# Attention's last product as three fp32r products, with q and M split high and low

**Profile.** One profiled execution on the slowest core, in us unless ns is written; L12 is line 12 of the kernel. 1 busy time (PEld: TensorE's weight loads), 2 busy tenths in 40 slices (PEclk: granted clock), 3 DMA queues, 4 the chain that ended last, 5 costly groups with the idle time before them and its releaser, 6 DMA issues.

```text
span 616.5 us, 10218 instructions
## 1 busy us (share of the span) xinstructions
PE 589.8 (96%) x3285; PEld 497.9 (81%) x3285; DVE 522.0 (85%) x1164; ACT 403.9 (66%) x619; POOL 374.9 (61%) x361
## 2 busy tenths in 40 slices
PE   4999999999999999999999999999999999999985
PEld 4787889788897879878797788978899687987875
DVE  2779889798888989898897988979798888989697
ACT  2777656839767577766768487674877667685641
POOL 5556655765655766557557566557575576566644
PEclk9999999999999999999999999999999999999998
DMA  8003001500022000500004000230004000020001
GB/s 275 28 2 132 6 2 43 162 2 0 1 109 97 0 0 25 163 16 0 0 34 170 0 0 0 82 123 0 0 0 176 28 0 0 34 102 1 1 1 70
DMA packets 11461, 29.02 MB, mean 47 GB/s; under 512 B 2592, under 2 KB 4272, under 8 KB 11440
## 3 DMA queue, kind: packets, MB, share of 16 engines
q1 hardware_dynamic: 10960, 28.35, 13.4%
q10 hardware_dynamic: 480, 0.41, 0.2%
HBM read 20.37 MB, written 8.39 MB: 47 GB/s over the span
## 4 chain that ended last, share of the span: by engine, by line
PE 71%; issue 9%; POOL 8%; DVE 6%; ACT 4%; DMA 1%; POOLq 0%; SPq 0%; DVEq 0%; ACTq 0%
PE bank L1478 19%; PE bank L1484 9%; PE bank L1605 8%; PE bank L1594 7%; PE bank L1649 6%; PE bank L1616 4%; PE bank L1551 4%; POOL gl L262 3%; PE bank L1570 3%; PE bank L1561 2%; PE bank L1578 2%; PE bank L1538 2%; PE bank L1471 2%; ACT L630 1%; POOL hTl L267 1%
## 5 line engine op out<-in xcount | busy, mean ns | idle before, releaser
L262 POOL TENSOR_TENSOR gl<-fw,gh 128x512 fp32r<-128x512 f32 x80 | 103.4, 1308 | 48.7 <-ACT gh L635 30.0
L620 ACT ACTIVATE fw<-bank,b1c 128x512 f32<-128x512 f32 x96 | 62.2, 685 | 61.8 <-PE bank L1484 61.8
L417 POOL TENSOR_TENSOR sqs<-fw 128x512 f32<-128x512 f32 x48 | 63.5, 1324 | 56.3 <-ACT fw L620 56.3
L923 DVE SCALAR_TENSOR_TENSOR fw<-bank,b1c,rb 128x512 f32<-128x512 f32 x96 | 67.8, 746 | 22.3 <-ACT rb L626 22.2
L267 POOL TENSOR_TENSOR hTl<-hT,hTh 128x512 fp32r<-128x512 f32 x40 | 53.6, 1355 | 48.9 <-ACT hTh L639 34.4
L630 ACT ACTIVATE fw<-fw,vec 128x512 f32<-128x512 f32 x96 | 74.1, 809 | 4.3 <-DVE fw L923 3.8
L392 POOL TENSOR_TENSOR rsf<-vef,neghalf 128x4 f32<-128x4 f32 x48 | 50.0, 1042 | 42.7 <-DVE vef L914 42.0
L1605 PE MATMUL bank<-K,XN 128*128 128x256 f32 x256 | 61.7, 384 | 0.0
L1649 PE MATMUL bank<-M,qT 128*128 128x256 f32 x256 | 60.0, 382 | 0.0
L392 POOL TENSOR_TENSOR rs<-ve,neghalf 128x2 f32<-128x2 f32 (+1 forms) x48 | 40.3, 840 | 31.6 <-DVE ve L1020 20.7
L626 ACT ACTIVATE rb<-bank 128x512 f32<-128x512 f32 x48 | 28.4, 591 | 38.6 <-PE bank L1578 38.6
(11 more groups left out here) (157 smaller groups left out, 1589.6 us busy)
## 6 DMA issues: line engine op xcount, KB each, us to landing
X<-in_L_attn_x_dram SPq DMA_DIRECT2D x16, 512.0 KB, 6.1
RES<-in_L_attn_x_dram SPq DMA_DIRECT2D x16, 512.0 KB, 4.3
out_dram<-RES SPq DMA_DIRECT2D x14, 512.0 KB, 2.8
XNB<-in_L_ffn_qweights_dram SPq DMA_DIRECT2D x2, 512.0 KB, 7.8
out_dram<-RES SPq DMA_DIRECT2D x4, 256.0 KB, 2.1
RES<-in_L_ffn_qweights_dram SPq DMA_DIRECT2D x1, 512.0 KB, 8.8
Y<-in_L_ffn_lora_a_dram ACTq DMA_DIRECT2D x4, 96.0 KB, 5.7
Wp<-in_L_attn_Wv_dram SPq DMA_DIRECT2D x1, 256.0 KB, 8.2
```

What stands on the lines that cost most here:

```text
L262: engine.tensor_tensor(gl[:, h, m, :], fw[:, h, m, :], gh[:, h, m, :].bitcast(F32), ALU.subtract).then_inc(g_low[h][m], 1)
L417: pool.tensor_tensor(sqs[:, h, :], fw[:, h, 0, :], fw[:, h, 1, :], ALU.add).then_inc(sqs_ready[h], 1)
L620: act.activation(fw[:, h, m, :], FB[h][m][:], ACT.Square, bias=b1c[:, m, j:j + 1]).then_inc(sq_ready[h], 1)
L923: dve.scalar_tensor_tensor(fw[:, h, m, :], FB[h][m][:], b1c[:, m, j:j + 1], rb[:, h, :], ALU.add, ALU.mult).then_inc(yn_ready[h], 1)
```

**Timings so far.**

| | us |
|---|---|
| median of 3 runs (617.32 to 617.86) | 617.35 |
| the profiled execution's own time | 618.35 |
| its span in the profile | 616.5 |
| TensorE matmul busy | 589.8 (96%) |
| TensorE weight load busy | 497.9 (81%) |
| VectorE busy | 522.0 (85%) |
| ScalarE busy | 403.9 (66%) |
| GpSimd busy | 374.9 (61%) |
| mean granted TensorE clock | 0.997 |

**Computes.**

```python
xn = _layernorm(x)
# attention, 16 heads of depth 16
q = elu(xn @ Wq + bq) + 1.0
k = elu(xn @ Wk + bk) + 1.0
k = k / sqrt(sum(k * k, axis=-1) + EPS)
v = xn @ Wv + bv
attn = (q @ k.T) @ v                      # per head
att = _layernorm(xn + attn @ Wo + bo) * gamma + beta
# FFN: w = (codes / 7.5 - 1) * scale, plus lora_b @ lora_a
h = xn
for blk in range(3):
    y = gelu(_layernorm(qlora_linear(h, 2 * blk)) * g + b)
    h = qlora_linear(y, 2 * blk + 1) + h
x = x + att + h
```

**Change tried.** q and M are each kept as a high part in fp32r and a low part (value minus high). The ELU of q now goes to the buffer `eq`, from which VectorE rounds the high part (`q_higher`), and GpSimd subtracts it for the low part (`q_lower`). ScalarE's copy of M rounds it to its high part, and VectorE subtracts that for the low part (`m_lower`). `attend` forms three fp32r products in place of one fp32 product.

The loads of factor A (`load_lora`) move from ScalarE's queue to SyncE's, behind the first codes; the other loads there stand in another order (Wq, second half of x, Wk, Wv). `lbT` and the bias rows lie in other buffers, to make room. In the head, two more `keep_busy` calls stand in TensorE's list and two of the four old ones come ahead of the transposes of factor B. The lists of stages of all engines, and the USES lists, are reordered, as in the extract of the body's TensorE list.

```diff
-        qT = [sb(f"qT{c}", [P, S]) for c in range(NC)]
+        qTh, qTl = ([sb(f"{n}{c}", [P, S], F32R) for c in range(NC)] for n in ("qTh", "qTl"))
-        M = sb("M", [P, NC, D])
+        Mh, Ml = (sb(n, [P, NC, D], F32R) for n in ("Mh", "Ml"))
...
             def head():
                 load_x(0, 0)
                 load_small()
                 load_codes(0)
+                load_lora()
+                load_projection(0, Wq, w_q)
+                load_x(0, 1)
+                load_projection(1, Wk, w_k)
                 load_projection(2, Wv, w_v)
-                load_projection(1, Wk, w_k)
...
+            def q_lower(i, h, m):
+
+                pool.wait_ge(q_high, nth(i, 2 * NC, h * NC + m))
+                pool.tensor_tensor(qTl[m][:, half(h)], eq[:, m, :], qTh[m][:, half(h)].bitcast(F32), ALU.subtract
+                                   ).then_inc(q_low[m], 1)
...
-                if h:
-                    act.wait_ge(q_ready, nth(i, 2 * NC, m))
+                if h or at != HEAD:
+                    act.wait_ge(q_low[m], i * 2 + h)
                 act.activation(eq[:, m, :], RB[r][:], ACT.Exp, bias=neg1[:, 0:1]).then_inc(eq_ready, 1)
...
-                act.activation(M[:].rearrange("p c d -> p (c d)"), RB[r][:], ACT.Copy).then_inc(m_ready, 1)
+                act.activation(Mh[:].rearrange("p c d -> p (c d)"), RB[r][:], ACT.Copy).then_inc(m_high, 1)
...
-                dve.scalar_tensor_tensor(qT[m][:, half(h)], eq[:, m, :], 1.0, RB[r][:], ALU.min, ALU.max
+                dve.scalar_tensor_tensor(eq[:, m, :], eq[:, m, :], 1.0, RB[r][:], ALU.min, ALU.max
                                          ).then_inc(q_ready, 1)
+
+            def q_higher(i, h, m):
+                dve.wait_ge(q_ready, nth(i, 2 * NC, h * NC + m))
+                dve.tensor_scalar(qTh[m][:, half(h)], eq[:, m, :], 1.0, 0.0, ALU.mult, ALU.add).then_inc(q_high, 1)
+
+            def m_lower(i, at):
+
+                r, n = rotating(i, ("m",), at)
+                dve.wait_ge(m_high, nth(i, 1, 0))
+                dve.tensor_tensor(Ml[:].rearrange("p c d -> p (c d)"), RB[r][:],
+                                  Mh[:].rearrange("p c d -> p (c d)").bitcast(F32), ALU.subtract).then_inc(m_ready, 1)
...
             def attend(i, p, at):
                 r = take(i, ("out", p), at)
-                pe.wait_ge(q_ready, nth(i, 2 * NC, p // 2 * NC + NC - 1))
+                for m in range(NC):
+                    pe.wait_ge(q_low[m], nth(i, 2, p // 2))
                 pe.wait_ge(m_ready, nth(i, 1, 0))
+                pairs = [(q, w, c) for q, w in ((qTl, Mh), (qTh, Ml), (qTh, Mh)) for c in range(NC)]
                 for t in range(2):
-                    for c in range(NC):
-                        ins = pe.matmul(RB[r][:, t * D:(t + 1) * D], qT[c][:, (2 * p + t) * P:(2 * p + t + 1) * P],
-                                        M[:, c, :], start=(c == 0), stop=(c == NC - 1))
+                    for n, (q, w, c) in enumerate(pairs):
+                        ins = pe.matmul(RB[r][:, t * D:(t + 1) * D], q[c][:, (2 * p + t) * P:(2 * p + t + 1) * P],
+                                        w[:, c, :], start=(n == 0), stop=(n == len(pairs) - 1))
                 ins.then_inc(rot_full[r], 1)
...
+                project_q(i, 0, 0, BODY)
                 project_q(i, 1, 0, BODY)
                 second_high(i, 1, 0, BODY)
-                project_q(i, 0, 0, BODY)
                 second_low(i, 1, 0)
+                first_high(i, 0, 1, BODY)
                 add_g(i, 0, BODY)
                 add_g(i, 1, BODY)
-                first_high(i, 0, 1, BODY)
                 first_low(i, 0, 1)
+                add_g(i, 2, BODY)
...
                 project_q(i, 1, 1, BODY)
-                add_g(i, 7, BODY)
+                make_vk(i, BODY)
                 spread_rstd(i, 1, 1, BODY)
                 second_high(i, 0, 1, BODY)
-                make_vk(i, BODY)
+                make_m(i, BODY)
                 second_low(i, 0, 1)
-                make_m(i, BODY)
```

More of the change, by code:

```diff
@@ L189, in block_kernel @@
         BD = sb("BD", [P, NC * P])
-        M = sb("M", [P, NC, D])
+        Mh, Ml = (sb(n, [P, NC, D], F32R) for n in ("Mh", "Ml"))
         Y = sb("Y", [P, 2, 2, D])
+        lbT = [RES[:, HT + l, :].rearrange("p (c n) -> p c n", c=NC) for l in range(4)] + [
+            BD[:].rearrange("p (c n) -> p c n", c=NC), G[:, 0, :].rearrange("p (c n) -> p c n", c=NC)]
         la = Y[:].rearrange("p a t d -> p (a t) d")[:, 0:NBLK, :]
-        b_qk, b_v = G[0:2].rearrange("p c d -> p (c d)"), M[0:1, 0, :]
+        b_qk, b_v = eq[0:2, 0, :], Y[0:1, 1, 1, :]
         bank = [ctx.enter_context(nc.psum_tensor(f"bank{n}", [P, BANK], F32)) for n in range(8)]
@@ L239, in block_kernel @@
                 "guess_sq_ready", "guess_off_ready", "rk_ready", "kh_ready", "g_done", "g_copied"))
-        eq_ready, q_ready, bd_ready, m_ready = (
-            sem(n) for n in ("eq_ready", "q_ready", "bd_ready", "m_ready"))
+        eq_ready, q_ready, q_high, bd_ready, m_high, m_ready = (
+            sem(n) for n in ("eq_ready", "q_ready", "q_high", "bd_ready", "m_high", "m_ready"))
+        q_low = [sem(f"q_low{m}") for m in range(NC)]
         y_ready, ln2_stats, ln2_mean, ln2_var, ln2_rstd, z_ready, res_ready = (
@@ L275, in load_x, with load_lora @@
                              ).then_inc(x_loaded[h], 16)
+            def load_lora():
+                for l in range(2):
+                    for c in range(NC):
+                        sp.dma_start(la[(2 * l + c) * R:(2 * l + c + 1) * R],
+                                     lora_a.rearrange("(j two) r d -> two r j d", two=2)[l]).then_inc(w_la, 16)
             def load_codes(g):
@@ L451, in head @@
                 dequantise(1)
+                ln1_root(0, 1)
                 dequantise(2)
                 dequantise(3)
-                ln1_root(0, 1)
                 dequantise(4)
+                dequantise(5)
                 qk_lower(0)
                 qk_lower(1)
-                base_xn(0, 0, HEAD)
                 add_squares(0, 0, 0)
                 add_squares(0, 1, 0)
+                base_xn(0, 0, HEAD)
                 ffn_root(0, 0, 0)
                 ffn_root(0, 1, 0)
[L463 to L466, removed]
                 base_xn(0, 1, HEAD)
                 base_xn(0, 2, HEAD)
+                base_xn(0, 3, HEAD)
+                g_lower(pool, 0, 0, 0, 0)
+                g_lower(pool, 0, 0, 0, 1)
+                g_lower(pool, 0, 1, 0, 0)
                 h_lower(pool, 0, 0, 0, 0)
+                q_lower(0, 0, 0)
                 h_lower(pool, 0, 0, 0, 1)
+                add_squares(0, 0, 1)
+                q_lower(0, 0, 1)
                 h_lower(pool, 0, 1, 0, 0)
                 h_lower(pool, 0, 1, 0, 1)
-                add_squares(0, 0, 1)
+                ffn_root(0, 0, 1)
                 add_squares(0, 1, 1)
-                ffn_root(0, 0, 1)
-                base_xn(0, 3, HEAD)
+                q_lower(0, 1, 0)
                 ffn_root(0, 1, 1)
-                ln1_root(1, 0)
                 g_lower(pool, 0, 0, 1, 1)
@@ L491, in head @@
                 g_lower(pool, 0, 0, 2, 1)
+                ln2_root(0, 1)
                 ln2_root(0, 2)
@@ L498, in body @@
                 add_squares(i, 0, 0)
+                base_xn(i, 0, BODY)
                 ffn_root(i, 0, 0)
-                base_xn(i, 0, BODY)
                 base_xn(i, 1, BODY)
+                base_xn(i, 2, BODY)
                 add_squares(i, 1, 0)
-                base_xn(i, 2, BODY)
+                base_xn(i, 3, BODY)
                 ffn_root(i, 1, 0)
@@ L507, in body @@
                 g_lower(pool, i, 1, 0, 0)
+                h_lower(pool, i, 0, 0, 1)
                 h_lower(pool, i, 0, 0, 0)
-                h_lower(pool, i, 0, 0, 1)
+                h_lower(pool, i, 1, 0, 1)
                 h_lower(pool, i, 1, 0, 0)
-                h_lower(pool, i, 1, 0, 1)
                 add_squares(i, 0, 1)
+                q_lower(i, 0, 0)
+                ffn_root(i, 0, 1)
                 add_squares(i, 1, 1)
-                ffn_root(i, 0, 1)
-                base_xn(i, 3, BODY)
+                q_lower(i, 0, 1)
                 ffn_root(i, 1, 1)
+                ln1_root(i + 1, 0)
+                q_lower(i, 1, 0)
                 g_lower(pool, i, 0, 1, 1)
-                ln1_root(i + 1, 0)
                 g_lower(pool, i, 1, 1, 0)
@@ L538, in tail @@
                 base_xn(i, 0, TAIL)
+                base_xn(i, 1, TAIL)
                 ffn_root(i, 0, 0)
-                base_xn(i, 1, TAIL)
+                add_squares(i, 1, 0)
                 base_xn(i, 2, TAIL)
-                add_squares(i, 1, 0)
+                base_xn(i, 3, TAIL)
                 ffn_root(i, 1, 0)
@@ L559, in tail @@
                 h_lower(pool, i, 0, 1, 1)
+                q_lower(i, 1, 0)
+                add_squares(i, 0, 2)
+                q_lower(i, 1, 1)
                 ln2_root(i, 0)
-                add_squares(i, 0, 2)
```

(153 more changed lines are left out.)

221 lines of the change are left out of this document (107 added, 114 removed), and 19 rows, old and new, of tables (BODY_USES, HEAD_USES, TAIL_USES).

**Outcome.** Run time went down by 1.2%.

The changed kernel took 610.24 us (608.66 to 611.23, 4 runs) beside 617.61 us (617.32 to 618.39) for the kernel before: a ratio of 0.9875, 95% interval 0.9861 to 0.9888, or 7.4 us less. The profiled execution was the fastest of the four, 608.66 us with a span of 606.9 us.

What follows compares the result with a forecast made beforehand. The prediction took the kernel as bound by TensorE, busy 71.96 of 73.20 us in a middle batch. From 617.35 us it took 9.3 for the shorter product and added 1 for lost slack, head zero: 609 us, range 603 to 614.

Steps and rivals of the forecast that it cites:

- The shorter product: 0.29 us per call: Attention product in `attend`: three fp32r products take 1.44 us per call where the fp32 product took 1.73.
- Nearly all on the path, as TensorE hardly rests: TensorE's stream: 32 calls saving 0.29 us each give 9.3 us, nearly all of it off the kernel's time.
- The added work costs 1 us: Roundings and subtractions on VectorE and GpSimd leave less slack for the FFN norms' chains: 1 us lost, whole kernel.
- 66.5 and 50: Busy us per batch expected of VectorE (of 72 us) and GpSimd with the added work, both under TensorE.
- The head counted as zero, within 2 us: First 20 us: possible delay of first weight transposes against other loads moving forward, taken as zero, 2 us either way.
- factor A would come too late for the first weights: Head: factor A, queued behind 512 KB of codes, may delay the first weight transposes; inside the 2 us allowance.

**Why the prediction was right, and which of its reasons were not.**

The forecast was 609 us from 617.35 us, in a range of 603 to 614; measured were 610.24 us beside 617.61 us, and a second time 608.91 us beside 618.38 us. That the sum came out near the truth was luck, as two errors cancelled: the new product is worth less than I said, and the new orders and loads, which I counted as nothing, bring the rest.

**The main cause.** The changed kernel is faster for two reasons of about equal size. With its new orders and loads but the old fp32 product the kernel took 613.99 us beside 617.41 us, which is 3.4 us of the gain. The three fp32r products, with the work that feeds them, bring the other part: a pass of the loop, which is one batch, falls from 72.09 to 71.63 us, batch 0 by 0.3 us and the tail by 0.5 us, so about 3.6 us in all (6 x 0.46 + 0.3 + 0.5). What remains between single executions, up to 3.1 us, is the start of the head: in two executions of the same changed kernel (608.66 and 611.66 us) the first FFN product starts at 18.57 and 21.66 us, and everything behind it takes the same time to 0.1 us.

**The shorter product: 0.29 us per call, right.** A call of the product took 1.41 to 1.49 us in place of 1.73, and TensorE's busy time in a pass fell by 1.09 us between the two products, against 4 x 0.29 = 1.16 us in my sum.

**"Nearly all on the path, as TensorE hardly rests": wrong, and the step that failed.** TensorE was 98% busy, and still less than half of what its stream lost came off the time: 1.09 us less work, 0.62 us more idle time, 0.47 us gained per pass. The high busy share showed that other work happened to fill the waits, not that no chain stood behind it. The product stood in that place: TensorE ends the first product of the third FFN block, then runs one call of the attention's product and a transpose while ScalarE squares and GpSimd adds the squares, and only then can it turn the squares. That chain took 2.82 us in the changed kernel, 2.81 us with the fp32 product. The product and the transpose fill 2.3 us of it in fp32 and 2.0 us as fp32r products, and the rest is idle: this call's saving bought nothing.

The other three calls stand in the stretch between TensorE's transposes of the first half's root and of the second half's. It took 7.37 us with the fp32 product, without a wait, 6.87 us in the changed kernel, with a wait of 0.29 us for the root, and 6.87 us with one of the three products left out, with waits of 0.40 and 1.10 us. So the gain of a pass, 0.5 us, was made here, and here too it ended at a chain of other engines. From the first product of the second half on, VectorE and GpSimd are busy almost without a break until the root: with one product less TensorE turned the squares 0.37 us earlier in this stretch, and the root came no earlier.

The counter-test is the strongest number of this case: with one of the three products left out, TensorE had 1.68 us less to do per pass, the pass stayed at 71.61 us, and the kernel took 608.76 us beside 608.91 us with all three.

**The added work costs 1 us: too much.** VectorE came to 64.4 us of a 71.6 us pass and GpSimd to 50.3 us; I had said 66.5 and 50. With all of the added work taken away the pass took 71.62 us against 71.63, so at its places in the changed kernel it costs nothing in the loop. Its places matter: with the same stages put into the old orders where I chose, the kernel took 682.94 us, 65 us more than the kernel before. In one of its waits GpSimd's 1.47 us subtraction for q stands ahead of the sum of squares that TensorE waits for. How the 65 us divide among such places, other waits and the lower clock behind them was not separated, and how much a better placing there would give was not tried.

**The head counted as zero, within 2 us: too small.** The first FFN product starts 0.9 to 4.0 us earlier, in the slowest and the fastest execution of the changed kernel. In the kernel before, TensorE first waited 8.0 us for factor B, then ran 16 small matmuls whose results nobody reads (`keep_busy`), and came to the transpose of the small vectors only at 12.25 us. In the changed kernel those 16 run during the wait. ScalarE issued the vectors' loads behind the four of factor A (2.07 us); now they go ahead, and the transpose comes at 7.77 us, or at 9.55 us in the slowest execution. With only the four loads put back it comes at 10.49 us, the first FFN product starts at 22.60 us, no earlier than the 22.55 us of before, and the kernel took 612.51 us (ratio 0.9922, against 0.9875 and 0.9842 for the change). So the head gains nothing without the moved loads. Whether they gain anything without the moved `keep_busy` calls, and what the two added calls are worth, was not tried. I had feared that factor A would come too late for the first weights. It did not, as those now start at 12.00 us in the fastest run, ahead of the 14.49 us of before.

**The new orders as such** were no term of my sum. With the fp32 product kept, they and the loads take about 0.3 us from each pass (72.42 to 72.09 in the one shown), 1.7 us from the tail and 1.4 us from the start, and cost 1.5 us in batch 0. TensorE's busy time in a pass falls by 0.51 us without one product fewer. Which exchange of stages does it was not isolated.

**What to carry to other kernels.**

A busy share of 98% on the leading engine does not make each of its instructions worth its duration: for each stage that becomes shorter, look what the next wait behind it waits for, and measure from that chain's start to its end, since work that stands in a chain's shadow is worth nothing once it is shorter than the chain. A cheap counter-test is to leave out even more of the same work; if the time stands still, the chain must be moved or shortened and not the work. New stages on engines that take their lists in order have no price of their own: the same roundings and subtractions cost nothing in the loop of one order, and a kernel with them at other places, in the old orders, was 65 us slower.

**What the runs showed of the hardware.**

TensorE's pace changes in the head, by a factor of two. In every run the first 16 small matmuls of `keep_busy` took 3.4 to 3.8 us, about 0.22 us each; at the higher of its two levels, 2.4 GHz, 32 of them take 3.77 us, 0.12 us each. In the fastest run TensorE was busy from 3.46 us, idle for 0.27 us before the vectors' transpose, and all 32 following matmuls ran at the quick pace. Where the vectors came later (an idle stretch of 0.76 us with the fp32 product, 0.88 with two products, 1.71 without the added work, 2.15 in the change's slowest run, 2.50 with the loads of factor A put back) the 32 took 5.3 to 5.8 us, and in the change's slowest run the granted clock reads 0.55 and 0.60 over 10 to 14 us, which is mostly the lower level of 1.2 GHz. So a late landing of a few KB went with 1.4 to 1.9 us on top of its own delay. That the idle stretch alone is the cause is not shown: in three of these heads (0.76, 0.88 and 2.50 us) TensorE was at the slow pace before it already, with 0.85 to 0.87 us for the three transposes of factor B, which take 0.49 us in the fastest run and in the change's slowest. The granted clock is recorded as 1.00 during the first 16 matmuls although their pace is half; the pace is the safer reading there. The clock can fall in the loop too: in the kernel with the split in the old orders it was busy for 1.74 us of 4.00, and over the 7 us behind that the granted clock averages 0.76. The Trainium skill, page "TensorE: Matmul & The Clock Gate", section "What's actually happening", says that how many matmuls run cold varies from run to run of the same kernel; the two heads of the changed kernel agree.

VectorE's scaling of k, two inputs in SBUF, took 0.68 us for three of the four pieces in a pass of the kernel before and 1.79 us for the fourth, which starts 0.04 us after GpSimd's sum of squares, itself 1.29 us long. VectorE and then GpSimd in the kernel before:

```profile
350.08 1.79 DVE L982 TENSOR_TENSOR K<-K,rk 128x512 f32<-128x512 f32 x1
```

```profile
350.04 1.29 POOL L417 TENSOR_TENSOR sqs<-fw 128x512 f32<-128x512 f32 x1
```

The Trainium skill, page "SBUF — State Buffer", section "Who interferes with whom", has the two engines share one pair of ports as an exclusive lock; by that rule VectorE's instruction would end about its own duration, 0.68 us, after GpSimd's (an estimate), and it ended 0.54 us after it, which roughly agrees. In the pass of the changed kernel all four pieces take 0.68 us, and the group's busy time in the whole kernel falls from 31.5 to 22.0 us. This is the largest part of the reason why VectorE took 25.3 us of new work and became only 7.8 us busier (522.0 to 529.8 us); with the old product in the new orders it was busy for 512.7 us.
